# Eight halves of the experts' down products computed in the fold, gelu per half, in place of four whole ones in the feed-forward drain

## The diff under test

The down products and their gelu leave the feed-forward stage. The fold gets two banks `pG`, each for four blocks of experts of one tile. Half k is tile k // 2, blocks 0 to 3 or 4 to 7. Halves 0 and 1 stand ahead of the fold's first columns, half 2 + k behind the columns of group k; half k waits until gelu k-2 has left its bank. Two small PSUM tiles, `pv` and `pg`, move into the banks of `pb` and `pw`, with two waits for it.

```diff
@@ -1207,7 +1207,6 @@
     x2_ready, y_back, xm_ready, h2_back, h2_ready = (t.sem(n) for n in ("x2_ready", "y_back", "xm_ready", "h2_back", "h2_ready"))
     cov_ready = t.sem("cov_ready")
     w_turned, w_kept = t.sem("w_turned"), t.sem("w_kept")
-    g_ready, gelu_ready = t.sem("g_ready"), t.sem("gelu_ready")
     loaded = t.sem("loaded")
     ident, mod = w["ident"], w["mod"]
     EPS = (EPS_LN_ATTN, EPS_LN_ATTN, EPS_LN)
@@ -1226,8 +1225,6 @@
 
     AHEAD = 3
     W_FIRST, W_BANKS = 2, (pC, pXf)
-    EXPERTS = BATCH + HIDDEN + 1
-    pG = banks["K"][:].rearrange("p a n -> p (a n)").rearrange("p (e t) -> p e t", e=EB)
     IOTA_FIRST, IOTA_PIECES = 4, 8
 
     def weights_at(it):
@@ -1396,11 +1393,6 @@
             if inside(b, BATCH):
                 act.wait_ge(min_ready, b + 1)
                 nc.scalar.activation(ez[:, b % 2, :, :], ez[:, b % 2, :, :], ACT.Exp).then_inc(e_ready, 1)
-
-            n = it - EXPERTS
-            if inside(n, LOCAL_TILES):
-                act.wait_ge(g_ready, n + 1)
-                nc.scalar.activation(w["act_e"][:, n, :, :], pG, ACT.Gelu_apprx_tanh).then_inc(gelu_ready, 1)
 
         return body
 
@@ -1497,15 +1489,6 @@
                     last = nc.tensor.transpose(W_BANKS[k % 2][:, q, :], blocks[4 * k + q], ident[:])
                 last.then_inc(w_turned, 1)
 
-            n = it - EXPERTS
-            if inside(n, LOCAL_TILES):
-
-                pe.wait_ge(z_ready, BATCH * FC)
-                wait_free(pe, gelu_ready, n, depth=1)
-                for e in range(EB):
-                    last = nc.tensor.matmul(pG[:, e, :], w["downT"][:, e, :], w["h2T"][:, n // JT, n % JT * P:(n % JT + 1) * P], start=True, stop=True)
-                last.then_inc(g_ready, 1)
-
         return body
 
     def sync(sp):
@@ -1618,16 +1601,18 @@
         gate = t.sb("gate", [P, LOCAL, D])
         gate_row = t.sb("gate_row", [P, LOCAL, D])
         pc = [t.ps(f"pc{i}", [P, 3, D + 1]) for i in range(2)]
-        pg = t.ps("pg", [P, LOCAL, D])
         pm = t.ps("pm", [P, 512])
-        pv = t.ps("pv", [P, 2, QB])
         pw = t.ps("pw", [P, QB, NK])
-        pb = t.ps("pb", [1, QB, NK])
+        pb = t.ps("pb", [P, QB, NK])
+        pG = [t.ps(f"pG{i}", [P, EB // 2, P]) for i in range(2)]
+        pv = pb[:].rearrange("p g k -> p (g k)")[:, 0:2 * QB].rearrange("p (a g) -> p a g", a=2)
+        pg = pw[:].rearrange("p g k -> p (g k)")[:, 0:LOCAL * D].rearrange("p (b d) -> p b d", b=LOCAL)
         vec_kept, moments, m_turned, mm_ready = (t.sem(n) for n in ("vec_kept", "moments", "m_turned", "mm_ready"))
         q_ready, prod_ready, mean_ready, var_ready, ve_ready, inv_ready = (
             t.sem(n) for n in ("q_ready", "prod_ready", "mean_ready", "var_ready", "ve_ready", "inv_ready"))
         scale_ready, keys_ready, shift_ready, w_ready = (t.sem(n) for n in ("scale_ready", "keys_ready", "shift_ready", "w_ready"))
         gate_made, gate_spread, gate_kept = (t.sem(n) for n in ("gate_made", "gate_spread", "gate_kept"))
+        g_ready, gelu_ready = t.sem("g_ready"), t.sem("gelu_ready")
         block = ctx.enter_context(nc.Block())
         ident = w["ident"]
         N = 1.0 / (BATCH * SEQ)
@@ -1653,27 +1638,47 @@
         def _(act):
             A = nc.scalar.activation
 
+            def gelu(k):
+
+                act.wait_ge(g_ready, k + 1)
+                n, part = k // 2, k % 2
+                A(w["act_e"][:, n, part * EB // 2:(part + 1) * EB // 2, :], pG[part][:], ACT.Gelu_apprx_tanh).then_inc(gelu_ready, 1)
+
             act.wait_ge(m_turned, 1)
             A(gT[:], pv[:, 0, :], ACT.Copy).then_inc(vec_kept, 1)
             A(bT[:], pv[:, 1, :], ACT.Copy).then_inc(vec_kept, 1)
             act.wait_ge(gate_spread, 1)
-            A(gate_row[:], pg[:], ACT.Copy).then_inc(gate_kept, 1)
+            A(gate_row[:], pg, ACT.Copy).then_inc(gate_kept, 1)
+            for k in range(2):
+                gelu(k)
             for k in range(G):
 
                 act.wait_ge(prod_ready, k + 1)
                 A(mean[:, span(k)], pc[k % 2][:, 0:groups[k][1], D], ACT.Copy).then_inc(mean_ready, 1)
+                gelu(2 + k)
             act.wait_ge(w_ready, 2)
-            A(w["bkey"][:], pb[:].rearrange("p g k -> p (g k)"), ACT.Copy)
+            A(w["bkey"][:], pb[0:1, :, :].rearrange("p g k -> p (g k)"), ACT.Copy)
 
         @block.tensor
         def _(pe):
+            def down(k):
+
+                n, part = k // 2, k % 2
+                wait_free(pe, gelu_ready, k)
+                for i in range(EB // 2):
+                    last = nc.tensor.matmul(pG[part][:, i, :], w["downT"][:, part * EB // 2 + i, :],
+                                            w["h2T"][:, n // JT, n % JT * P:(n % JT + 1) * P], start=True, stop=True)
+                last.then_inc(g_ready, 1)
+
             nc.tensor.transpose(pv[:, 0, :], grow[:], ident[0:QB, 0:QB])
             nc.tensor.transpose(pv[:, 1, :], brow[:], ident[0:QB, 0:QB])
 
+            down(0)
             pe.wait_ge(moments, MEAN)
             nc.tensor.transpose(pm[0:1, 0:P], cm[:, D:D + 1], ident[:]).then_inc(m_turned, 1)
             pe.wait_ge(moments, MEAN_ROW)
             nc.tensor.matmul(pm[:, P:2 * P], mrow[:], mrow[:], start=True, stop=True).then_inc(mm_ready, 1)
+            down(1)
             pe.wait_ge(gate_made, LOCAL)
             for b in range(LOCAL):
                 last = nc.tensor.matmul(pg[:, b, :], w["ones"][:], gate[:, b, :], start=True, stop=True)
@@ -1692,6 +1697,8 @@
 
             def keys(k):
                 pe.wait_ge(keys_ready, k + 1)
+                if k == 0:
+                    pe.wait_ge(gate_kept, 1)
                 for g in range(QB)[span(k)]:
                     last = nc.tensor.matmul(pw[:, g, :], wqT[:, g, :], keysS[:, g, :], start=True, stop=True)
                 return last
@@ -1699,12 +1706,14 @@
             for it in range(G + 4):
                 if inside(it, G):
                     columns(it)
+                    down(2 + it)
                 if inside(it - 4, G):
                     last = keys(it - 4)
             last.then_inc(w_ready, 1)
             pe.wait_ge(shift_ready, G)
+            pe.wait_ge(vec_kept, 2)
             for g in range(QB):
-                last = nc.tensor.matmul(pb[:, g, :], shift[:, g:g + 1], keysT[:, g % PH, :, g // PH], start=True, stop=True)
+                last = nc.tensor.matmul(pb[0:1, g, :], shift[:, g:g + 1], keysT[:, g % PH, :, g // PH], start=True, stop=True)
             last.then_inc(w_ready, 1)
 
         @block.vector
```

## What the kernel has to compute

```python
# x: 16 x 256 x 128; 1024 experts, 8 heads, 32 keys per side, top 8
h = layernorm(x) * (1 + ca) + sa
x = x + ga * encoder(h)              # linear attention and a feed-forward of 512
h = layernorm(x) * (1 + cb) + sb     # "h2" in the kernel
q = h @ w_q                          # batch norm over all 4096 tokens
q = (q - mean) * rsqrt(var + 1e-5) * gamma + beta
sim = q . keys                       # 2 sides x 8 heads x 32 keys
indices, scores = top 8 of the sums of the two sides' top 8
wd, wu = down_embed[indices], up_embed[indices]
a = gelu(h . wd)                     # the down product
out = sum(softmax(scores) * a * wu)
x = x + gb * out
```

## Where the time went without the edit

| | before |
|---|---|
| time, median of 3 | 687.6 us (687.5 to 687.62) |
| profiled execution, its own time | 683.72 us |
| its span, slowest core (6) | 681.8 us |
| PE busy | 593.5 us (87%) |
| DVE busy | 526.4 us (77%) |
| POOL busy | 463.2 us (68%) |
| ACT busy | 379.2 us (56%) |
| mean granted TensorE clock, core 6 | 0.917 |

### One profiled run, no edit

One profiled execution on the slowest core, in us unless ns is written; L12 is line 12 of the kernel. 1 busy time (PEld: TensorE's weight loads), 2 busy tenths in 40 slices (PEclk: granted clock), 3 DMA queues, 4 the chain that ended last, 5 costly groups with the idle time before them and its releaser, 6 DMA issues. The chain is left out here.

```text
span 681.8 us, 12768 instructions; the slowest of 8 cores (679.7 to 681.8 us)
## 1 busy us (share of the span) xinstructions
PE 593.5 (87%) x4079; PEld 463.5 (68%) x4079; DVE 526.4 (77%) x1490; ACT 379.2 (56%) x733; POOL 463.2 (68%) x563
## 2 busy tenths in 40 slices
PE   5999899999997799999999999789999977827577
PEld 5765556565644588778877788678888866405567
DVE  3778877777753888888888888977988864589964
ACT  3675667676753556565565665547777743123331
POOL 3367675767641889999999999943788642257770
PEclk9999999999998799999999999989999999555656
DMA  8300000000002110111240121000000000000000
GB/s 223 81 2 1 2 0 2 2 0 1 2 0 67 32 32 32 32 43 52 54 150 33 32 62 33 1 1 1 1 1 1 1 2 1 0 1 1 5 5 9
DMA packets 12577, 17.12 MB, mean 25 GB/s; under 512 B 2096, under 2 KB 9184, under 8 KB 12384
## 3 DMA queue, kind: packets, MB, share of 16 engines
q1 hardware_dynamic: 12512, 16.32, 8.4%
HBM read 15.92 MB, written 0.33 MB: 24 GB/s over the span
## 5 line engine op out<-in xcount | busy, mean ns | idle before, releaser
L1017 POOL TENSOR_TENSOR qry_weigh<-qry_qf,qry_ksb 128x512 f32<-128x512 f32 x64 | 96.7, 1511 | 0.2 <-POOL qry_wsum L1021 0.2
L1061 ACT ACTIVATE qry_qf<-qry_qf 128x512 f32<-128x512 f32 x64 | 40.2, 628 | 84.2 <-DVE qry_qf L951 84.1
L523 POOL TENSOR_TENSOR key_half<-key_sq 128x256 f32<-128x256 f32 x64 | 46.8, 732 | 57.6 <-ACT key_sq L762 57.6
L1166 PEld LDWEIGHTS mid_O<-w_G,qry_qnT 128*128 128x128 f32 x512 | 62.6, 194 | 4.8 <-ACT qry_qnT L1085 2.0
L1021 POOL TENSOR_TENSOR qry_wsum<-qry_weigh 128x256 f32<-128x256 f32 x64 | 60.7, 949 | 6.5 <-DVE qry_den L958 1.5
L1166 PE MATMUL mid_O<-w_G,qry_qnT 128*128 128x128 f32 x512 | 63.4, 277 | 1.5 <-ACT qry_qnT L1085 1.5
L658 PE MATMUL key_pG<-key_arg,w_h 128*128 128x512 f32 x128 | 61.7, 607 | 1.7 <-ACT key_arg L768 1.7
L1009 POOL TENSOR_TENSOR qry_shift<-qry_sq 128x256 f32<-128x256 f32 x64 | 46.9, 732 | 22.9 <-ACT qry_sq L1055 11.9
L369 DVE TENSOR_REDUCE key_rmax<-key_pD 128x1 f32<-128x512 f32 x64 | 43.9, 685 | 18.1 <-PE key_pD L91 18.1
L963 DVE SCALAR_TENSOR_TENSOR qry_qn<-qry_qf,qry_den 128x1024 f32<-128x1024 f32 x32 | 52.1, 1628 | 1.1
L386 DVE TENSOR_TENSOR key_arg<-key_pD,key_diag 128x512 f32<-128x512 f32 x64 | 44.3, 692 | 2.2
(11 more groups left out here) (311 smaller groups left out, 1763.0 us busy)
## 6 DMA issues: line engine op xcount, KB each, us to landing
qry_ksb<-ks_rows SPq DMA_DIRECT2D x16, 512.0 KB, 4.2
w_wq<-in_L_ffn_w_q SPq DMA_DIRECT2D x1, 1024.0 KB, 11.6
w_x<-in_L_attn_x SPq DMA_DIRECT2D x1, 768.0 KB, 10.2
w_G<-in_L_attn_Wk SPq DMA_DIRECT2D x1, 512.0 KB, 3.5
w_G<-in_L_attn_Wq SPq DMA_DIRECT2D x1, 512.0 KB, 7.6
w_G<-in_L_attn_Wv SPq DMA_DIRECT2D x1, 512.0 KB, 10.1
w_G<-in_L_attn_Wo SPq DMA_DIRECT2D x1, 512.0 KB, 10.6
w_down<-in_L_ffn_down_embed SPq DMA_DIRECT2D x1, 512.0 KB, 10.4
```

The costliest lines, as they stand in the source:

```text
L523: nc.gpsimd.tensor_tensor(half[:, u, :, :], heads[:, :, 0:DH // 2], heads[:, :, DH // 2:DH], ADD).then_inc(sq_halved, 1)
L1017: nc.gpsimd.tensor_tensor(weigh[:, cols], qf[:, n % 3, cols], ksb[:, b % 2, cols], MUL).then_inc(weighed, 1)
L1166: last = nc.tensor.matmul(pO[:, 0, 0:D], qnT[:, p, :], kv[:, b, p, :], start=(p == 0), stop=(p == PAIRS - 1))
```

## Measured

New time over old: 1.0037, so close to no change.

The change makes the kernel slower by 0.37%: 688.87 us (median of 20 executions, 685.49 to 691.61) against 687.41 us (20 executions), ratio 1.0037 with a 95% interval of 1.0021 to 1.0053. In three of the 20 executions of the kernel before, a whole die ran at a lower clock; such executions are left out of every ratio and count here, and without them its median is 687.09 us.

What follows compares the result with a forecast made beforehand. TensorE was taken as the fold's limit from the third half on. Moved work gave -0.4 to -1.7 us, a longer-held clock another 1 to 2 us saved; sum -2.2 us, so 685.4 us, 682.0 to 690.0 in 8 of 10 cases.

Steps and rivals of the forecast that it cites:

- The drain gets 6.2 us shorter: Feed-forward drain: four steps without products and gelu save 5.9 us; with the last gelu gone too, 6.2 us in all.
- The first columns begin 1.8 us later: Fold: two halves ahead delay first columns 1.8 us, last columns 6.6; fold 4.5 us longer at 2.4 GHz, 5.8 at 1.2.
- The moved work alone gives -0.4 to -1.7 us: Drain and fold together: 6.2 us saved against 4.5 to 5.8 us added, before any effect of the clock.
- A fuller fold holds the clock longer: Fold: more TensorE work should keep the clock up longer; if as far as the first scores, another 1 to 2 us saved.
- The strongest way to a slower kernel: Thin drain and idle fold start drop the clock; halves and columns double, about 694 us; slower in any way given 0.21.
- Nothing changes behind the scores: From the first scores to the kernel's end: the prediction's sum has no term for this stretch.
- The rival: Fold, from the follow-up experiments: the halves ahead of its columns make the kernel slower, all eight cores about equally; no chance given.

## Looking back

### Why the prediction was wrong

The main cause: with the products gone, the drain keeps TensorE busy only 3.92 of 6 us (5.21 before), its clock falls from 2.4 to 1.2 GHz in the drain or where the fold begins on a part of the cores, stays there for 7 to 17 us, and such a core takes 2 to 5 us longer over drain and fold (five of sixteen in two profiles of the changed kernel; of eight cores before none fell before its fold had run for 1.8 us, and those falls lasted 3.4 us). One of the five falls came 10.2 us behind the hidden layer's last step, ahead of where the first product had stood; with the products put back beside the halves such a fall came too, at 10.0 us, but was over after 3.5 us and not after 17. The other four came at the drain's end, where no dense drain had one. 67 of 256 cores ended over 683 us, 41 of 280 before; the slowest of eight sets the time. Three filler matmuls in each drain iteration brought the changed kernel from 688.64 to 685.98 us, level with the kernel before (ratio 0.9996), and in their profile no core lost the clock in the drain or at the fold's start. A smaller loss struck every core: the last write of the output took 2.2 to 2.6 us in place of 1.5 to 1.6.

The forecast was 685.4 us, 2.2 us faster; measured were 688.87 us, 0.37% slower. By its steps:

- *The drain gets 6.2 us shorter.* It got 5.76 us shorter wherever the clock held: right, slightly too large. A step was put at 1.7 us and is 1.9, so four steps save 5.3 us and not 5.9; and by the forecast's own figures (3.22 less 1.7, four times) the saving would be 6.1, not 5.9.
- *The first columns begin 1.8 us later, TensorE idles 1.7 us for the gelu, the last columns begin 6.6 us later, and the fold gets 4.5 us longer at 2.4 GHz or 5.8 at 1.2.* The first columns began 1.5 us later (3.69 us into the fold, 2.22 before), the idle time was 1.71, the last columns began 5.8 us later and the fold took 23.84 us, 5.7 more than the 18.15 of a core that had the full clock at its start. The smaller figure supposed that the rest of the fold would run at 2.4 GHz; its last 4.9 us ran at 1.2 GHz (7.0 before), and the way from the last columns to the scores stayed at 10.0 us (10.1 before).
- *The moved work alone gives -0.4 to -1.7 us.* Against a typical core of the kernel before, -1.3 us: 42.8 us of drain and fold became 41.55. That holds only since six of the eight cores before had a fold of 19.1 to 19.6 us, after a short loss of clock at its start. The prediction had read one core, the slowest, whose fold took 18.15; against it the balance is zero.
- *A fuller fold holds the clock longer, perhaps up to the first scores, for another 1 to 2 us.* This is the step that failed. Cores that kept the clock through the drain kept it until 36 to 39 us behind the hidden layer's last step, 34 to 36 before; the scores follow at 41.5 and took 2.04 us (2.05 before): nothing gained there. The clock's effect that counted lay in the drain and the first half of the fold, and had the other sign.
- *The strongest way to a slower kernel: the thin drain drops the clock before the halves run, about 694 us.* This was the mechanism, taken for the less likely one and sized too large. It struck 2 of 8 cores in one profile and 3 of 8 in another; the clock came back during the fold, while the halves ran. The core hit hardest in the first paid 2.67 us in the drain and 1.9 in the fold, in the second 4.8 in the fold. The forecast weighed it from the rows of one core; for the kernel's time what counts is the chance that any of eight is hit.
- *Nothing changes behind the scores.* The sum has no term for it. From the scores to ScalarE's last copy it did not (90.8 us, 90.9 before), but the last write of the output took 2.2 to 2.6 us from issue to landing on all 24 cores of three profiles (the changed kernel twice, and with filler), against 1.5 to 1.6 on all 40 cores of the five others. That is some 0.8 us for every core. It is not the fold: with the products and gelus in both places, and the same fold, the write took 1.55 us. Its cause stays open.

The rival, that the halves make the fold itself too long, explains with the last write why the typical core gained nothing (681.0 and 681.1 us against 680.9), not the loss: of the eleven profiled cores of the changed kernel that kept the clock through the drain, ten took 679.6 to 682.0 us, like those of before (679.7 to 681.8). Leaving the products out altogether, with the old fold, made the middle core 5.35 us shorter and the slowest 4.9; with filler the slowest became another 3.1 us shorter, with 5 and 4 executions. So a part of what the filler gives is no repair of this change.

A part of the lateness, before and after, arises ahead of the drain. Ten of the 64 profiled cores began it at 547.2 us or later, the others at 543.7 to 547.0. All ten had their clock at 1.2 GHz for 3.4 to 10.2 us from about 210 us on, and of the 54 others only four had; the eleventh core of the changed kernel, at 684.0 us, is one of those ten. What decides which core is hit stays open, and the kernel before was not run with filler.

### What to carry to other kernels

Work taken out of a stretch in which TensorE waits for other engines may be what kept its clock up; look at its busy time per window there, before and after, and if it gets thin, fill its idle time with matmuls that nobody reads, placed so that no step waits for them. With several cores that end together, weigh a cost that strikes each core now and then by the chance that any of them is struck, read more than the slowest core's trace, and hold the spread of the cores against that of the kernel before in the same set of runs: its slowest core lay 3.8 us above the median of its execution in one set and 4.85 in another. Moving work to a later stretch helps only if that stretch waits for something else: here the fold's chain ran through the same engine, and 5.76 us saved came back as 4.3 to 5.7. Read the trace to its very end too: a write that nobody had touched became 0.8 us longer.

### What the runs showed of the hardware

- The clock fell without a long pause of TensorE. The longest idle time in the changed kernel's drain was 1.86 us, which stands in the kernel before too; behind it no idle time was over 0.71 us, and 0.63 us stood between the phases. It fell all the same on five of sixteen profiled cores, on four of them at the end of the drain.
- Useless matmuls cost next to nothing where TensorE waits for ScalarE: 0.83 us of them in a step of 1.9 us left the step at 1.9 us, and the whole drain grew by 0.33 us.
- At 1.2 GHz a step of the thin drain took 2.6 us in place of 1.9, not twice as long: its covariance grew from 0.71 to 1.23 us, while ScalarE's two copies kept their 0.56 and 0.38 us. The stretch that ran at 1.2 GHz, from 10.2 us on, took 10.2 us in place of 7.5.
- On cores 6 and 7 of the changed kernel with filler the granted clock stood at 0.81 from 576 to 582 us, with TensorE busy all of the time; their folds took 24.5 and 24.05 us, those of the other cores 22.9 to 23.84. It is a third level beside 1.00 and 0.50, and stood on no other profiled core in drain or fold.
- A fill of 1.80 us on GpSimd, which reads nothing, held VectorE's normalisation up from 0.59 to 1.87 us.
- The last DMA, of the same 64 KB, took 1.5 to 1.6 us to land in five other profiles and 2.2 to 2.6 in three profiles of the changed kernel, with and without filler, on all eight cores of each; no run shows why.
